# Last group reordered, its inverse root and the later tokens' split on GpSimd, five weight pieces behind the first expert gathers

### What is the reference?

```python
# x is (4, 1024) token numbers
h = softmax(coeff[x]) @ (bases + lang_bias) * sqrt(D) + lang_bias[2] * 0.1      # D = 256
# attention with q = k = v = p, 16 heads of 16
a = layernorm(h); p = heads(a @ Wv.T + bv)
h = h + merge(softmax(p @ p.T / sqrt(16)) @ p) @ Wo.T + bo
# experts: 8, the two best per token, 512 wide
a = layernorm(h); logits = a @ router
w, e = softmax(top2(logits)), argtop2(logits)
gate, up = split(a @ w13[e]); y = (silu(gate) * up) @ w2[e]
h = h + sum_k w[k] * y[k]
```

### What was edited?

- In the last group: the rows of the group before it are normalised, halved and weighed between the steps of the fold; statistics are taken between the copies of the rows; ranks, tiles and places come before the normalisation. The three Newton steps of the inverse root run on GpSimd (`last_scales`), beside VectorE. The last rows are halved behind the slots' one-hot matrices, and `experts_of_tiles` comes behind `slots_out`.
- The lower halves of pieces 19 to 21 are made behind the first four gathers of the experts, instead of beside the tail of attention. Pieces 22 and 23 are loaded there, and split wholly on GpSimd, one behind the gather of tile 4 and one behind that of tile 5, instead of an upper half on ScalarE and a lower one on GpSimd before those gathers' turn.
- For batches 1 to 3 the split of the tokens (`tokens_split`) and the copy of the queries' rows (`xq`) move from VectorE to GpSimd; notes of slots are issued one group later there, ahead of the weight pieces.

```diff
--- before.py
+++ after.py
...
-    te_f = qf[0:1].rearrange("p g q -> p (g q)").bitcast(F32)[:, 0:(E - 1) * ECOLS].rearrange("p (e t) -> p e t", e=E - 1)
+    te_f = acc_s[0:1].bitcast(BF16)[:, 0:(E - 1) * ECOLS].rearrange("p (e t) -> p e t", e=E - 1)
...
@@ -222,6 +222,7 @@
             pieces.append((w13[e, P * c:P * c + P, :], g.w13_p[:, 0, c, e, :], g.w13_p[:, 1, c, e, :]))
     for e in range(E):
         pieces.append((w2[e].rearrange("(c p) d -> p c d", p=P), g.w2_p[:, 0, :, e, :], g.w2_p[:, 1, :, e, :]))
+    LATE = HG
     W13 = 2 * E
     BESIDE = W13 + EARLY
 
@@ -308,7 +309,7 @@
                 store_h(grp - 1)
             if grp >= 2:
                 store_x(grp - 2)
-        for n in range(BESIDE, len(pieces)):
+        for n in range(BESIDE, BESIDE + WB):
             load(n)
         store_x(GROUPS - 2)
...
@@ -429,7 +430,7 @@
                 pe.wait_ge(xT_copied, 2 * batch + 1)
             batch = preparing(grp + 1, 2)
             if batch is not None:
-                pe.wait_ge(xq_copied, batch + 1)
+                pe.wait_ge(ak_copied, batch + 1)
...
+        def last_scales():
+            step = Chain(pool, pool_scales)
+            pool.wait_ge(seeded, 1)
+            for _ in range(3):
+                step(pool.tensor_tensor(t1[:], y[:], y[:], ALU.mult))
+                step(pool.tensor_tensor(t1[:], t1[:], var[:], ALU.mult))
+                step(pool.tensor_scalar(t1[:], t1[:], -0.5, 1.5, ALU.mult, ALU.add))
+                step(pool.tensor_tensor(y[:], y[:], t1[:], ALU.mult))
+            step(pool.tensor_tensor(t1[:], moments[:, :, 0], y[:], ALU.mult))
+            pool.tensor_copy(rstd[:], y[:])
+            step(pool.tensor_scalar(mean[:], t1[:], -1.0, None, ALU.mult))
+            pool.sem_inc(scaled, 1)
+            pool.tensor_tensor(gap[:, LAST % 2, 0, :], spread[:], y[:], ALU.mult).then_inc(gap_ready, 1)
...
+        def tokens_split(batch):
+            slots = ak_one[:, :, 0:NSPLIT * NA].rearrange("p t (s n) -> p t s n", n=NA)
+
+            def twice(src):
+                return src.unsqueeze(2).to_broadcast([P, KT, 2, NA])
+
+            pool.wait_ge(ak_mm, batch)
+            pool.tensor_copy(slots[:, :, 5], xa)
+            split(pool.tensor_copy(slots[:, :, 0:4:3], twice(xa)))
+            split(pool.tensor_tensor(a_res[:, 0], xa, slots[:, :, 0], ALU.subtract))
+            split(pool.tensor_copy(slots[:, :, 1:5:3], twice(a_res[:, 0])))
+            split(pool.tensor_tensor(a_res[:, 1], a_res[:, 0], slots[:, :, 1], ALU.subtract))
+            split(pool.tensor_copy(slots[:, :, 2], a_res[:, 1]))
+            pool.tensor_copy(ak_rep[:], ak_one[:].unsqueeze(2).to_broadcast([P, KT, 4, PART])).then_inc(ak_ready, 1)
+
+        def queries(batch):
+            pool.wait_ge(ak_copied, batch + 1)
+            pool.tensor_copy(g.xq[0:32, S * batch:S * batch + S].rearrange("p (j r) -> p j r", j=NJ),
+                             g.ak[0:32, S * batch:S * batch + S].rearrange("p (r j) -> p j r", j=NJ)).then_inc(xq_copied, 1)
...
@@ -694,16 +731,20 @@
         for grp in range(GROUPS):
             if preparing(grp, 2) is not None:
                 values(preparing(grp, 2))
+                tokens_split(preparing(grp, 2))
+            if preparing(grp, 3) is not None:
+                queries(preparing(grp, 3))
             if initial and grp == GROUPS - HG:
                 pool.wait_ge(krb_ready, NBATCH)
+            for noted_grp in range(GROUPS - 2):
+                if grp == noted_grp + (3 if noted_grp < LATE else 2):
+                    note(noted_grp)
             for n in pieces_of(grp):
                 pool.wait_ge(w_in[n % WB], 16 * (n // WB + 1))
                 pool.tensor_copy(pieces[n][1], raw(n)).then_inc(w_hi, 1)
                 low(n)
-            if grp >= 1:
-                note(grp - 1)
-        for n in range(BESIDE, BESIDE + WB):
-            low(n)
+        note(GROUPS - 2)
+        last_scales()
         pool.wait_ge(row_ready, 1)
...
+    def loads_left(sp):
+        for n in range(BESIDE + WB, len(pieces)):
+            sp.wait_ge(w_lo, n - WB + 1)
+            sp.dma_start(raw(n), pieces[n][0]).then_inc(w_in[n % WB], 16)
+
     def lows_left(pool):
-        for n in range(BESIDE + WB, len(pieces)):
+        for n in range(BESIDE, BESIDE + WB):
             pool.wait_ge(w_hi, n + 1)
             pool.tensor_tensor(pieces[n][2], raw(n), pieces[n][1], ALU.subtract).then_inc(w_lo, 1)
+
+    def piece_left(pool, n):
+        pool.wait_ge(w_in[n % WB], 16 * (n // WB + 1))
+        pool.tensor_copy(pieces[n][1], raw(n)).then_inc(w_hi, 1)
+        pool.wait_ge(w_hi, n + 1)
+        pool.tensor_tensor(pieces[n][2], raw(n), pieces[n][1], ALU.subtract).then_inc(w_lo, 1)
+
+    left = (loads_left, lows_left, [lambda pool, n=n: piece_left(pool, n) for n in range(BESIDE + WB, len(pieces))])
...
         gap_exp(LAST)
         act.activation(g.warm[0:1, 0:1], g.ident[0:1, 0:1], ACT.Silu)
-        for n in range(BESIDE + WB, len(pieces)):
-            high(n)
...
-            if grp == LAST:
-                dve.sem_inc(scaled, 1)
-
-        def normal_rows(grp):
+
+        def normal_values(grp):
             h = h1s[:, grp % 2, :, 0:D]
-            if grp >= 2:
-                dve.wait_ge(x_stored[grp % 2], 16 * (grp // 2))
             for kk in range(2):
                 last = dve.tensor_scalar(xn[:, kk, :], h[:, kk, :], rstd[:, kk:kk + 1], mean[:, kk:kk + 1], ALU.mult, ALU.add)
             link(last)
+
+        def upper_rows(grp):
+            if grp >= 2:
+                dve.wait_ge(x_stored[grp % 2], 16 * (grp // 2))
             link(dve.tensor_copy(rows_h[:, grp % 2, :, 0:D], xn[:]))
+
+        def lower_rows(grp):
             dve.tensor_tensor(rows_h[:, grp % 2, :, D:2 * D], xn[:], rows_h[:, grp % 2, :, 0:D], ALU.subtract)
+
+        def normal_rows(grp):
+            normal_values(grp)
+            upper_rows(grp)
+            lower_rows(grp)
+
+        def last_stats(kk):
+            link(dve.bn_stats(stats[:, kk, :], h1s[:, LAST % 2, kk, 0:D]))
+
+        def last_seeds():
+            for kk in range(2):
+                last = dve.bn_aggr(moments[:, kk, :], stats[:, kk, :])
+            link(last)
+            link(dve.tensor_scalar(var[:], moments[:, :, 1], EPS, None, ALU.add))
+            link(dve.tensor_scalar(seed[:], var[:].bitcast(I32), 1, None, ALU.logical_shift_right))
+            dve.tensor_tensor(spread[:], top[:, :, 1], top[:, :, 0], ALU.subtract)
+            dve.tensor_scalar(y[:].bitcast(I32), seed[:], -1.0, 1597463007.0, ALU.mult, ALU.add).then_inc(seeded, 1)
 
...
+                dve.wait_ge(ak_ready, batch)
...
             dve.tensor_copy(g.ak[:, S * batch:S * batch + S], PS[:, UB, :].bitcast(BF16)).then_inc(ak_copied, 1)
-            dve.tensor_copy(g.xq[0:32, S * batch:S * batch + S].rearrange("p (j r) -> p j r", j=NJ),
-                            PS[0:32, UB, :].bitcast(BF16).rearrange("p (r j) -> p j r", j=NJ)).then_inc(xq_copied, 1)
...
@@ -1207,8 +1277,6 @@
                 tokens_shifted(preparing(grp, 0))
             if preparing(grp, 1):
                 tokens_normal(preparing(grp, 1))
-            if preparing(grp, 2):
-                tokens_split(preparing(grp, 2))
             if preparing(grp, 3):
                 shift_rows(preparing(grp, 3))
             if initial and grp == GROUPS - HG:
@@ -1223,46 +1291,51 @@
                 query_features(grp + 1, 1)
             if initial and grp == 0:
                 pairs_last()
+            if preparing(grp, 1):
+                tokens_out(preparing(grp, 1), 0)
+            if preparing(grp, 2):
+                keys_out(preparing(grp, 2))
             if grp >= 2:
                 weigh(grp - 2)
             if grp == LAST:
                 rank_read_out(grp - 1)
                 places_out(grp - 1)
                 normalise(grp - 1)
-                normal_rows(grp - 1)
             if preparing(grp, 0):
                 tokens_varied(preparing(grp, 0))
-            if preparing(grp, 1):
-                tokens_out(preparing(grp, 1), 0)
-            if preparing(grp, 2):
-                keys_out(preparing(grp, 2))
             if initial and grp == GROUPS - HG:
                 flag_out()
             if 1 <= grp < LAST:
                 rank_read_out(grp - 1)
             dve.wait_ge(summed, GQUADS * (grp + 1))
             dve.tensor_scalar(acc_s[:], PS[:, ACC, :], TINY, None, ALU.add).then_inc(acc_copied, 1)
+        normal_values(LAST - 1)
         fold_out(LAST)
+        upper_rows(LAST - 1)
         place_blocks(LAST)
+        lower_rows(LAST - 1)
+        weigh(LAST - 1)
         copy_rows(LAST, 0)
+        dve.wait_ge(h_copied, 2 * LAST + 1)
+        last_stats(0)
         copy_rows(LAST, 1)
         choose(LAST)
-        weigh(LAST - 1)
+        last_stats(1)
+        last_seeds()
         rank_read_out(LAST)
         tiles_out()
-        normalise(LAST)
         places_out(LAST)
-        last_rows()
-        weigh(LAST)
         last_slots()
```

(25 more changed lines are left out.)

### What did one profiled run look like?

How to read it: one execution, slowest core, us unless ns; L and a number is a source line. 1 busy time by engine, 2 the same in 40 slices (tenths; PEclk the granted TensorE clock), 3 DMA queues, 4 the chain that set the end, 5 groups by cost and what they waited for, 6 DMA issues and landing times.

```text
span 859.9 us, 16526 instructions
## 1 busy us (share of the span) xinstructions
PE 756.9 (88%) x5200; PEld 298.7 (35%) x5250; DVE 503.1 (59%) x1575; ACT 544.5 (63%) x515; POOL 355.0 (41%) x305
## 2 busy tenths in 40 slices
PE   3699998999989899989999997199999999999992
PEld 2233222222222222222222222145555555555551
DVE  7634558556766566865664477845555554555450
ACT  0468998989999999989999996212222222222220
POOL 6760000330264133043113317166666666666652
PEclk9999999999999999999999998589999999999997
DMA  1030101322103101210111025279999999999973
GB/s 41 2 96 1 38 12 39 27 36 62 50 13 39 50 13 50 63 50 13 38 51 50 13 62 104 85 130 161 159 165 152 166 160 159 164 161 156 156 122 39
DMA packets 141362, 67.72 MB, mean 79 GB/s; under 512 B 114822, under 2 KB 136984, under 8 KB 141294
## 3 DMA queue, kind: packets, MB, share of 16 engines
q1 hardware_dynamic: 125262, 49.33, 28.9%
q0 software_dynamic: 16032, 17.55, 14.2%
HBM read 22.52 MB, written 17.57 MB: 47 GB/s over the span
## 4 chain that ended last, share of the span: by engine, by line
PE 69%; DVE 17%; ACT 6%; issue 5%; another core or an unknown queue 1%; POOL 1%; DMA 0%; SPq 0%; ACTq 0%; POOLq 0%; DVEq 0%
PE PS L1471 19%; PE PS L360 19%; PE PS L1480 11%; PE PS L348 9%; ACT shared L759 5%; PE PS L403 2%; DVE room L795 2%; DVE room L789 2%; PE PS L380 2%; PE PS L404 2%; DVE room L787 2%; PE PS L446 1%; DVE room L791 1%; PE PS L387 1%
## 5 line engine op out<-in xcount | busy, mean ns | idle before, releaser
L759 ACT ACTIVATE shared<-PS 128x1536 f32<-128x1536 f32 x342 | 464.6, 1523 | 36.7 <-PE PS L348 35.8
L360 PE MATMUL PS<-shared,va 128*32 128x512 f32 x2048 | 277.6, 615 | 5.1 <-DVE room L1244 4.7
L638 POOL DMA_INDIRECT slots<-pair_no,room x60 | 59.9, 998 | 352.0 <-DVE room L916 338.1
L1471 PE MATMUL PS<-w_p,room 128*128 x783 | 185.0, 379 | 1.9
L348 PE MATMUL PS<-room,ak 32*128 32x512 bf16 x1024 | 136.7, 392 | 20.2 <-ACT shared L759 11.8
L1521 ACT ACTIVATE shared<-PS 128x512 f32<-128x512 f32 x68 | 40.6, 597 | 162.7 <-PE PS L1471 162.7
L1437 POOL DMA_INDIRECT out<-room,idx_tok x68 | 110.7, 1628 | 67.4 <-ACT room L1526 37.8
L1552 DVE SCALAR_TENSOR_TENSOR shared<-shared,room,PS 128x512 f32<-128x512 f32 x68 | 50.8, 747 | 124.7 <-ACT shared L1521 124.7
L348 PEld LDWEIGHTS PS<-room,ak 32*128 32x128 bf16 x1024 | 33.4, 91 | 217.0 <-ACT shared L759 175.0
L1480 PE MATMUL PS<-shared,room 128*128 x816 | 101.2, 273 | 8.5 <-issue 6.5
L1471 PEld LDWEIGHTS PS<-w_p,room 128*128 128x128 f16 x816 | 79.8, 98 | 83.0 <-issue 0.6
(11 more groups left out here) (279 smaller groups left out, 596.9 us busy)
## 6 DMA issues: line engine op xcount, KB each, us to landing
room<-w SPq DMA_DIRECT2D x24, 512.0 KB, 5.1
xrows<-room SPq DMA_DIRECT2D x16, 258.0 KB, 3.2
out<-room SPq DMA_DIRECT2D x16, 256.0 KB, 6.8
room<-room SPq DMA_TRANSPOSE x135, 4.1
room<-xrows,idx_tok POOLq DMA_INDIRECT x68
out<-room,idx_tok POOLq DMA_INDIRECT x68
slots<-pair_no,room POOLq DMA_INDIRECT x60, 6.7
xT<-xT SPq DMA_DIRECT2D x3, 256.0 KB, 4.4
```

The costliest lines, as they stand in the source:

```text
L360: last = pe.matmul(PS[32 * slot:32 * slot + 32, ACC, :], g.va[:, KT * (grp // HG) + kt, c, :], prob[:, (4 * quad + slot) % (RING * WIDE), ...
L638: pool.indirect_dma_start(g.slots, bass.IndirectOffsetOnAxis(pos_i[:, grp % 2, 2 * k + kk:2 * k + kk + 1].bitcast(U32), 0), g.pair_no[:, t ...
L759: act.activation(prob[:, at:at + n, :].rearrange("p n q -> p (n q)"), PS[:, buf:buf + n, :].rearrange("p c q -> p (c q)"), ACT.Exp).then_i ...
L1471: last = pe.matmul(PS[:, up_bank(k) + half, :], xsT[:, k, 2 * a + c, :], g.w13_p[:, w, c, ds(e, 1), FF * half:FF * half + FF].rearrange("p ...
```

### What were the times without the change?

| | |
|---|---|
| time, median of 3 runs | 865.88 us (864.46 to 869.17) |
| profiled execution, time | 861.74 us |
| its span | 859.9 us |
| busy in the span | PE 756.9, ACT 544.5, DVE 503.1, POOL 355.0 us |
| last exponential ends | 528.3 us |
| expert stage of TensorE starts | 564.46 us |
| mean granted TensorE clock | 0.973 |

### Did it help?

The edit hardly moved the run time (+0.40%).

The changed kernel takes 868.20 us (median of 42 runs) against 865.36 us of the kernel before (median of 42 runs): a ratio of 1.0040, 95% interval 1.0026 to 1.0054. By the ratio it is 3.5 us slower (the two medians alone differ by 2.8 us). Its profiled execution took 864.7 us, with a span of 862.9 us.

A forecast was written before the change was run, and what follows sets the result against it. ScalarE's exponentials were taken to bound up to 528 us, TensorE behind 564 us, a mostly VectorE serial chain between. Attention -3, down products -3.1, clock +0.5 gave -5.6 us: 860.3 us, 8 in 10 within 856 to 865.

The forecast's parts named there:

- The tail up to the first up product: Between attention and expert stage: reordered work and a faster cast let TensorE's up products start near 558.8 us instead of 564.46.
- The gate of the last piece: Before the first down product: it needs all 24 pieces, the last at 572.8 us, so starts 3.1 us earlier, not 5.7.
- The clock: TensorE before the down products: idling over 3 us may lower its granted clock, taken as 0.5 us lost.
- Attention: Batches in attention: token split and query copy, some 3 us per batch, leave VectorE; 3 us saved in all.
- The way to the other side: GpSimd slow, piece 23 behind 580 us, TensorE cold, nothing won in attention: 870.5 us; any slower result had chance 0.07.

### Why was the prediction wrong?

The prediction was 860.3 us, 5.6 us less than before; measured were 3.5 us more. Two things caused this. The larger one: TensorE's first down product needs the last of the 24 weight pieces, and the change made that piece late, which took back all that the shorter tail had gained and more. With nothing but the reordered tail the kernel took 0.9971 of the time before (0.9950 to 0.9992), 2.5 us less; with the tail and the changed preparation, but the pieces handled as before, 0.9995 (0.9979 to 1.0010); with the late pieces as well, 1.0040 (1.0026 to 1.0054). The late pieces thus cost 0.45%, 3.9 us (3.5 us when measured without the changed preparation). The second: the changed preparation of tokens, by the new order of work that it put on GpSimd, cost 0.24 to 0.29%, 2.1 to 2.5 us, in attention, where the prediction had put a gain of 3 us. Of the 9.1 us between forecast and measurement this sign is the greater part.

- **The tail up to the first up product: right.** The prediction had it 5.7 us earlier, by statistics, inverse root and row halving run beside other work and by a cast no longer held beside GpSimd. Counted from the last sum it comes 5.7 us earlier (29.3 us instead of 35.1), and the cast takes 0.17 us instead of 1.98.
- **The gate of the last piece: the rule right, its price not.** The prediction saw that the first down product waits for all 24 pieces and placed the last one's end 14.0 us after the first up product starts; it ended 14.4 us after it. The failed step is the next one, that the down product starts with it, 3.1 us earlier than before. TensorE's wait stands ahead of its loads of a flag and two expert numbers into registers. In the kernel before these ran beside the up products; now they came after the last piece, and with their arithmetic and the loop's start took 3.05 us. With the wait moved behind the loads, the down product started 0.19 us after the last piece. That kernel took 1.0017 of the time before (0.9995 to 1.0039), which is not clear of the 1.0040. From the last sum the down product came 0.2 us later than before, so that this term was worth nothing instead of 3.1 us.
- **The clock: right in kind, too small.** Taken were 0.5 us. After 6.7 us without a matmul the granted clock was 0.53 from 576 to 583 us (2.4 GHz before, mostly 1.2 after), and from the first to the second down product it took 5.59 us instead of 3.94: 1.65 us.
- **Attention: wrong in sign.** This is the other failed step. The prediction took 3 us off because the token split and the query copy leave VectorE, and TensorE was seen to wait 5.2 us for VectorE's late query features. But the split had stood in a hole, in which VectorE waits for TensorE's rows anyway: without it that wait grew, at 249 to 250 us from 3.14 to 4.88 us, over 80 to 520 us by 3.9 us, and TensorE's wait for the query features was 5.5 us. The wait row named who came last, not what had delayed it: before the two longest of the three waits (2.49 and 1.93 us) a VectorE instruction of 0.75 us had taken 2.50, beside a lower half on GpSimd. What the move did bring was a new order on GpSimd: notes of slots are issued a group later and the weight pieces run sooner, two more of them into the query features. VectorE instructions of 0.18 and 0.75 us then took 2.00 and 2.50 us, while GpSimd halved a piece in 2.2 us. With GpSimd's pieces held until the query features are made, and all else of the change in place, TensorE's wait for them fell to 1.5 us and the kernel took 0.9993 of the time before (0.9974 to 1.0011), against 1.0040; VectorE still waited for the rows, 71.0 us. That run frees the two instructions held in the kernel before as well, so its 4.1 us are more than what the new order alone cost. With the split back on VectorE but the notes still late, the long instructions stayed and the kernel took 1.0092. The whole preparation put back gave 1.0011 (0.9988 to 1.0033).
- **The way to the other side** was named as GpSimd's small steps and its large ones beside VectorE's casts running so slowly that the last piece ends behind 580 us, with nothing won in attention. The piece ended at 576.08 us. The small steps of the inverse root took 4.4 us, and VectorE waited 0.45 us for what GpSimd reads behind them. What was right in it is the cold start of TensorE and that attention brought nothing.

Single profiles do not give the size of attention's loss. Each is one execution, and the one with the whole preparation put back took 858.6 us where the median of its kernel is 863.4. The granted clock also differs between them: from 20 to 45 us it was 1.00 in the kernel before and 0.50 in the changed one, from 157 to 188 us 0.94 and 1.00, from 250 to 281 us 1.00 and 0.89. The sizes here are those of the timed runs. Open is why the kernel with late notes and VectorE's split, at 1.0092, is slower than the changed one. It leaves room for a gain by the moved split that the waits do not show.

That an instruction of VectorE waits for one of GpSimd and then runs at its usual length is what the Trainium skill says in SBUF — State Buffer, section "SBUF: two separate sides": the two share a pair of ports that one of them holds for a whole instruction, VectorE only for instructions with two SBUF inputs or in a mode that needs both ports. The trace agrees: the two held ones in the query chain read two operands in SBUF, while a cast from PSUM at 221.77 us took its usual 0.69 us beside a lower half on GpSimd from 220.23 to 222.36 us. The cast held for 1.98 us in the tail before has a single operand, in SBUF; whether it ran in such a mode no row here says.

### What carries over to other kernels?

When a serial stretch gets shorter, follow what else the next stage waits for, and count what its engine does between the end of that wait and its first instruction: the wait here was better put behind the register loads than before them. Work that stands in a hole of an engine may cost nothing there; look at what ended the idle time on either side of it before moving it to another engine. Where a wait row blames an engine for being late, look in its chain for an instruction that took longer than elsewhere. And a new order of work on GpSimd is judged by which VectorE instructions its long ones will now meet.

### What did the runs show of the hardware?

- Three register loads of TensorE with their arithmetic and the loop's start took 3.05 us when no matmul was left to run beside them. A load on TensorE took 0.30 us at the least, and up to 0.81 us, in the changed kernel.
- VectorE's scalar_tensor_tensor of 128x512 bf16, 0.75 us alone, took 2.50 us when it started 0.3 us after a GpSimd tensor_tensor of 2.27 us. Even a tensor_tensor of 128x16 went from 0.18 to 2.00 us, and a cast of 128x4 from 0.17 to 1.98.
- Twelve small dependent steps on GpSimd (128x2) came 0.27 us apart, nine like them on VectorE 0.20 us.
- A pause of TensorE of 4.4 us, and one of 6.7 us, was each followed by a first down product at the lower clock (2.74 us); one of 0.76 us was not (1.50 us).
